# Layer 2 of a four-layer graph network: features turned by a transposing transfer, values of two heads in one job, norm squares and roots by ScalarE

### What does this kernel compute?

```python
def _gat_layer(h, mask, b):
    scores = jnp.einsum('...nd,...md->...nm', h, h)
    scores = jnp.where(mask, scores, NEG)
    attn = jax.nn.softmax(scores, axis=-1)
    return jnp.einsum('...nm,...md->...nd', attn, h) + b
...
h = jnp.einsum('bnc,hdc->bhnd', x, Wh)
out_h = _gat_layer(h, mask[None, None], bh[None, :, None, :])
cat = jnp.transpose(out_h, (0, 2, 1, 3)).reshape(B, N, H * D)
z = jax.nn.leaky_relu(cat, negative_slope=0.2)
h2 = jnp.einsum('bnk,dk->bnd', z, Wo)
out2 = _gat_layer(h2, mask[None], bo)
z2 = jax.nn.leaky_relu(out2, negative_slope=0.2)
mu = jnp.mean(z2, axis=-1, keepdims=True)
var = jnp.mean(jnp.square(z2 - mu), axis=-1, keepdims=True)
out = (z2 - mu) * jax.lax.rsqrt(var + LN_EPS) * gamma + beta
```

### What was edited?

The TensorE transposes of the features and their PSUM bank are gone. ScalarE copies the values into SBUF, for heads 0 and 1 or 2 and 3 at once from one matmul job with 128 columns, and rounds a unit's values to fp16 in one half of HL. GpSimd subtracts for the low half. One transposing transfer of 128 x 1024 fp16 writes the first copy of FA, and after it two plain transfers write the swapped one. Squares and, in the two norms of layer 2, the roots move from GpSimd to ScalarE for most graphs. The first `turn_heads` of a graph moves from jt 5 to jt 7.

```diff
-        hi = sb("hi", [P, 2, HALF], F16)
-        lo = sb("lo", [P, 2, HALF], F16)
+        HL = sb("HL", [P, 2, T, 2 * D], F16)
         sq = sb("sq", [P, TD])
-        v_by_pair = sb("v_pairs", [P, TD])
-        v_pairs = v_by_pair[:, :].rearrange("p (q h d) -> p h q d", q=T // 2, h=2)
+        v_plain = sb("v_plain", [P, T, 2, D])
...
-                sp.wait_ge(hi_made, u["n"] + 1)
-                for half in range(2):
-                    cols_of = slice(half * HALF, (half + 1) * HALF)
-                    own = slice(half * D, (half + 1) * D)
-                    sp.dma_start(FA[0:D, par, 0, cols_of], hi[own, par, :]).then_inc(moved, 16)
-                    sp.dma_start(FA[D:P, par, 1, cols_of], hi[own, par, :]).then_inc(moved, 16)
                 sp.wait_ge(lo_made, u["n"] + 1)
-                for half in range(2):
-                    cols_of = slice(half * HALF, (half + 1) * HALF)
-                    own = slice(half * D, (half + 1) * D)
-                    sp.dma_start(FA[D:P, par, 0, cols_of], lo[own, par, :]).then_inc(moved, 16)
-                    sp.dma_start(FA[0:D, par, 1, cols_of], lo[own, par, :]).then_inc(moved, 16)
+                sp.dma_start_transpose(out=FA[:, par, 0, :].rearrange("p (t n) -> p t n", t=T),
+                                       in_=HL[:, par, :, :].rearrange("p t n -> p (t n)")).then_inc(stacked[par], 16)
+                sp.wait_ge(stacked[par], 16 * (u["n"] // 2 + 1))
+                sp.dma_start(FA[0:D, par, 1, :], FA[D:P, par, 0, :]).then_inc(features_in[par], 16)
+                sp.dma_start(FA[D:P, par, 1, :], FA[0:D, par, 0, :]).then_inc(features_in[par], 16)
...
+                if layer == 0 or b >= B - 2:
+                    pool.wait_ge(st_squared, 2 * n + 1)
+                    pool.tensor_tensor(sx, sx, sx, ALU.mult).then_inc(st_squared, 1)
...
-                pool.tensor_tensor(halves_of(V[:, u["n"] % 3, :, 1:D + 1]), v_pairs, halves_of(chans(bias)), ALU.add)\
+                pool.tensor_tensor(V[:, u["n"] % 3, :, 1:D + 1], plain_of(u), chans(bias), ALU.add)\
...
+            def feature_rest(u):
+
+                par = buf_of(u)
+                pool.wait_ge(v_copied, u["n"] + 1)
+                pool.wait_ge(hi_made, u["n"] + 1)
+                pool.tensor_tensor(HL[:, par, :, D:2 * D], plain_of(u), HL[:, par, :, 0:D], ALU.subtract)\
+                    .then_inc(lo_made, 1)
...
             def dot_unit(u):
                 b = u["b"]
                 if after(u):
+                    feature_rest(after(u))
                     values(after(u))
...
             def values(u):
 
-                for half in range(2):
-                    k, at = AX_AT["V", u["n"], half]
-                    act.wait_ge(ax_full[k], at + 1)
-                wait(act, v_made, u["n"])
-                act.activation(v_pairs, V_FULL, ACT.Copy).then_inc(v_copied, 1)
-                act.activation(sq[:, :].rearrange("p (h n) -> p h n", h=2), AX_both[:, :, 0:T // 2 * D], ACT.Square)\
-                    .then_inc(sq_made, 1)
-                act.wait_ge(sq_made, u["n"] + 1)
+                if leads(u):
+                    for half in range(2):
+                        k, at = AX_AT["V", u["n"], half]
+                        act.wait_ge(ax_full[k], at + 1)
+                    wait(act, v_made, u["n"])
+                    wait(act, lo_made, u["n"])
+                    if u["kind"] == "out":
+                        act.activation(halves_of(plain_of(u)), V_FULL, ACT.Copy).then_inc(v_copied, 1)
+                    else:
+                        act.activation(v_plain[:, :, :, :].rearrange("p t s d -> p (t s d)"),
+                                       AX_both[:, :, :].rearrange("p h n -> p (h n)"), ACT.Copy).then_inc(v_copied, 2)
                 act.wait_ge(v_copied, u["n"] + 1)
-                for k in range(2):
-                    act.sem_inc(ax_free[k], 1)
-
-            def features(u):
-
-                k, at = AX_AT["F", u["n"]]
-                act.wait_ge(ax_full[k], at + 1)
                 if u["n"] >= 2:
-                    act.wait_ge(features_in[buf_of(u)], moved_by(UNITS[u["n"] - 2]))
-                act.activation(hi[:, buf_of(u), :], AX[k][:, :], ACT.Copy).then_inc(hi_made, 1)
+                    act.wait_ge(stacked[buf_of(u)], 16 * (u["n"] // 2))
+                act.activation(HL[:, buf_of(u), :, 0:D], plain_of(u), ACT.Copy).then_inc(hi_made, 1)
+                if leads(u):
+                    for k in range(2):
+                        act.sem_inc(ax_free[k], 1)
+
+            def squares(u):
+                act.activation(tiles(sq[:, :]), plain_of(u), ACT.Square).then_inc(sq_made, 1)
+
+            def ln_squares(b):
+                n = B + b
+                act.wait_ge(ln_pool, 4 * n + 1)
+                act.activation(ln_sq[:, :], ln_xc[:, :], ACT.Square).then_inc(ln_pool, 1)
+
+            def ln_root(b):
+                act.wait_ge(ln_dve, ln_dve_at(2, b) + 3)
+                act.activation(ln_ve[:, :], ln_var[:, :], ACT.Ln, bias=eps_c[:, :], scale=1.0 / D).then_inc(ln_dve, 1)
+                act.wait_ge(ln_dve, ln_dve_at(2, b) + 4)
+                act.activation(ln_rstd[:, :], ln_ve[:, :], ACT.Exp, scale=-0.5).then_inc(ln_pool, 1)
+
+            def stat_squares(b):
+                n, sx = EARLY + b, st_x[:, (EARLY + b) % 2, :]
+                act.wait_ge(st_squared, 2 * n + 1)
+                act.activation(sx, sx, ACT.Square).then_inc(st_squared, 1)
+
+            def out_squares(n):
+                act.wait_ge(on_pool, 6 * n + 1)
+                act.activation(ln_sq[:, :], on_xc[:, :], ACT.Square).then_inc(on_pool, 1)
+
+            def out_root(n):
+                act.wait_ge(on_dve, 4 * n + 3)
+                act.activation(on_ve[:, :], on_var[:, :], ACT.Ln, bias=eps_c[:, :], scale=1.0 / D).then_inc(on_dve, 1)
+                act.wait_ge(on_dve, 4 * n + 4)
+                act.activation(on_rstd[:, :], on_ve[:, :], ACT.Exp, scale=-0.5).then_inc(on_pool, 1)
 
             def turned(b, chunk):
 
@@ -1116,19 +1160,29 @@
                     values(after(u))
                 if jt == LAG - 1 and 0 < u["n"] < LAST["n"]:
                     sums(UNITS[u["n"] - 1])
-                if jt == LAG - 1 and after(u):
-                    features(after(u))
+                if jt == 1 and after(u):
+                    squares(after(u))
+                if jt == 2 and is_head(u, 1) and b + 1 < B:
+                    ln_squares(b + 1)
+                if jt == 1 and is_head(UNITS[u["n"] - 1], 1) and u["n"] > 0 and b_of(u) + 1 < B:
+                    ln_root(b_of(u) + 1)
...
+                if jt == 3 and is_head(u, 2) and b > 1:
+                    stat_squares(b - 2)
+                if jt == 1 and is_head(u, 3) and 0 < b < B - 1:
+                    out_squares(b - 1)
+                if jt == 5 and is_head(u, 3) and 0 < b < B - 1:
+                    out_root(b - 1)
                 if jt == 6 and is_head(u, 0) and b > 0:
                     turned(b - 1, 1)
                 if jt == 6 and is_head(u, 2) and b + 1 < B:
                     turned_norm(b + 1)
-                if jt == 6 and is_head(u, 3):
+                if jt == 7 and is_head(u, 3):
                     turned(b, 0)
...
-            def feature_rest(u):
-
-                k, at = AX_AT["F", u["n"]]
-                par = buf_of(u)
-                dve.wait_ge(hi_made, u["n"] + 1)
-                dve.tensor_tensor(lo[:, par, :], AX[k][:, :], hi[:, par, :], ALU.subtract).then_inc(lo_made, 1)
-                dve.wait_ge(lo_made, u["n"] + 1)
-                dve.sem_inc(ax_free[k], 1)
...
                 n, out_unit = u["n"], u["kind"] == "out"
+                if not leads(u):
+                    return
...
+                width = D if out_unit else 2 * D
...
-                                    rows, w = node_tiles(u["b"], t, half, c), wh[half * D:(half + 1) * D, u["h"], :]
-                                last = pe.matmul(AX[half][c * CUT:(c + 1) * CUT, t * D:(t + 1) * D], rows, w,
+                                    rows = node_tiles(u["b"], t, half, c)
+                                    w = wh[half * D:(half + 1) * D, u["h"]:u["h"] + 2, :].rearrange("p h d -> p (h d)")
+                                last = pe.matmul(AX[half][c * CUT:(c + 1) * CUT, t * width:(t + 1) * width], rows, w,
                                                  start=(i == 0), stop=(i == chunks[-1]), skip_group_check=True)
                         if t == T // 2 - 1:
                             last.then_inc(ax_full[half], 1)
-
-            def features(u):
-                pe.wait_ge(v_copied, u["n"] + 1)
-                k = take_bank(AX_AT["F", u["n"]])
-                for q in range(T // 2):
-                    last = pe.transpose(AX[k][:, q * P:(q + 1) * P], v_by_pair[:, q * P:(q + 1) * P], ident[:, :])
-                last.then_inc(ax_full[k], 1)
...
-                if jt == LAG - 1 and after(u):
-                    features(after(u))
```

(109 more changed lines are left out.)

### What did one profiled run look like?

The page is one execution under the profiler, slowest core; times in us unless marked ns, Lnnn a source line. Parts: engine busy times, 40 slices in busy tenths (PEclk is TensorE's granted clock), DMA queues, the critical chain, the costliest instruction groups (busy, mean ns, idle before and its releaser), DMA issues.

```text
span 1995.1 us, 95063 instructions
## 1 busy us (share of the span) xinstructions
PE 1904.9 (95%) x43624; PEld 1563.2 (78%) x43624; DVE 1623.2 (81%) x1975; ACT 1243.6 (62%) x1886; POOL 1013.7 (51%) x742
## 2 busy tenths in 40 slices
PE   8998899999999999999999999999999999989998
PEld 6787799977777777777777777777777777767887
DVE  6999999567787878778787878788778877767998
ACT  5887676246666666666666666666666666654342
POOL 6676899432345444444544444553445454253653
PEclk7999999999999999999999999999999999999999
DMA  7000000011111111111111111111111111101111
GB/s 182 4 4 4 3 2 3 2 34 35 35 34 34 32 33 33 30 35 34 35 35 32 35 28 35 33 34 35 34 34 29 34 31 33 35 13 25 25 25 35
DMA packets 88255, 61.24 MB, mean 31 GB/s; under 512 B 45616, under 2 KB 86832, under 8 KB 87856
## 3 DMA queue, kind: packets, MB, share of 16 engines
q1 hardware_dynamic: 85632, 54.57, 11.2%
q10 hardware_dynamic: 2224, 0.59, 0.1%
HBM read 8.98 MB, written 4.19 MB: 7 GB/s over the span
## 4 chain that ended last, share of the span: by engine, by line
PE 69%; DVE 15%; ACT 5%; POOL 5%; issue 2%; DMA 2%; SPq 1%; ACTq 0%; POOLq 0%; DVEq 0%
PE ACC L1638 29%; PE S L1819 22%; PE S L1798 8%; DVE ring L1412 6%; PE AX L1862 3%; DVE ring L1266 2%; PE AX L1871 2%; PE AX L1839 2%; POOL sp_log L788 1%; POOL ln_sq L791 1%; DMA FA<-lo 1%; ACT ring L1066 1%; PE AX L1618 1%; DVE score L1421 1%; PE S L1695 1%
## 5 line engine op out<-in xcount | busy, mean ns | idle before, releaser
L1638 PEld LDWEIGHTS ACC<-V,ring 128*64 128x64 f32 x28672 | 953.5, 138 | 180.5 <-DVE ring L1266 34.0
L1412 DVE TENSOR_TENSOR ring<-ring,mask_self_t 128x1024 f32<-128x1024 f32 x640 | 822.1, 1287 | 270.0 <-ACT ring L1066 261.3
L1638 PE MATMUL ACC<-V,ring 128*64 128x65 f32 x28672 | 972.6, 223 | 29.7 <-DVE ring L1266 12.3
L1066 ACT ACTIVATE ring<-S,dot_bias 128x1024 f32<-128x1024 f32 x640 | 713.4, 1115 | 420.3 <-PE S L1819 384.4
L1819 PE MATMUL S<-FA 128*64 128x512 f16 x5120 | 666.5, 382 | 7.5 <-DMA FA<-lo 7.5
L1819 PEld LDWEIGHTS S<-FA 128*64 128x64 f16 x5120 | 253.3, 110 | 168.6 <-ACT ring L1066 15.9
L1266 DVE SCALAR_TENSOR_TENSOR ring<-S,pair_q,mask_t 128x1024 f32<-128x1024 f32 x256 | 315.1, 1272 | 15.1 <-DVE f_max L1278 4.6
L804 POOL TENSOR_TENSOR EV_both<-score,recip 128x512 f32<-128x512 f32 x64 | 115.4, 1803 | 222.3 <-DVE score L1421 222.2
L797 POOL TENSOR_TENSOR V<-v_pairs,bh_bc 128x512 f32<-128x512 f32 x64 | 95.4, 1490 | 164.9 <-ACT v_pairs L1086 164.9
L1798 PE MATMUL S<-parts,mask_t 128*128 128x128 bf16 x3072 | 172.0, 219 | 1.6 <-DVE o L1401 1.4
L1798 PEld LDWEIGHTS S<-parts,mask_t 128*128 128x128 bf16 x3072 | 171.6, 98 | 1.8 <-issue 1.8
(11 more groups left out here) (134 smaller groups left out, 2078.9 us busy)
## 6 DMA issues: line engine op xcount, KB each, us to landing
FA<-hi SPq DMA_DIRECT2D x320, 64.0 KB, 2.0
FA<-lo SPq DMA_DIRECT2D x320, 64.0 KB, 2.0
X<-in_x SPq DMA_DIRECT2D x16, 256.0 KB, 5.0
ring<-in_adj SPq DMA_DIRECT2D x8, 512.0 KB, 8.4
out_x<-X SPq DMA_DIRECT2D x16, 256.0 KB, 2.6
wh<-in_wh_t ACTq DMA_DIRECT2D x2, 64.0 KB, 6.5
bh_bc<-in_bh ACTq DMA_DIRECT2D x1, 128.0 KB, 9.7
w_gat<-in_w_gat ACTq DMA_DIRECT2D x4, 16.0 KB, 3.7
```

Of the source, the lines that this page charges most:

```text
L1066: act.activation(ring[:, jt, :], S[jt % 2][:, :], ACT.Exp, bias=dot_bias[:, n % 2:n % 2 + 1])\
L1412: dve.tensor_tensor(ring[:, jt, :], ring[:, jt, :], mask_self_t[:, jt, :], ALU.mult)\
L1638: last = pe.matmul(acc_of(t)[rows, :], ring[:, jt, t * P + c * CUT:t * P + (c + 1) * CUT], values, start=(jt == 0 and t % 4 == 0), stop=(j ...
```

### How long did it take before?

| | |
|---|---|
| median of 3 runs | 1996.92 us (1996.67 to 1997.26) |
| profiled execution | 1996.86 us, span 1995.1 us |
| TensorE busy, whole span | 1904.9 us (95%) |
| VectorE, ScalarE, GpSimd busy | 1623.2, 1243.6, 1013.7 us |
| busy in each 100 us of 860 to 1560 us (layer 2), mean | TensorE 97.45, VectorE 79.84, ScalarE 66.25, GpSimd 46.66 us |
| granted TensorE clock, same stretch | 1.00 in each of the seven parts |
| FA<-hi, FA<-lo | 320 transfers each, 64 KB, 2.0 us from issue to landing |
| GpSimd: power for ln_rstd, square of st_x, subtraction for ln_xc | 2490, 1924 and 1344 ns each |

### Faster or slower?

The edit saved 2.7% of the run time.

The changed kernel takes 1942.91 us (1941.99 to 1943.63), against 1996.8 us before: a ratio of 0.973, 95% interval 0.9713 to 0.9747, or 54 us less.

The account below looks back on a forecast made before the run. The prediction took TensorE, busy for 97% of the stretch, to bound layer 2. It summed 1997 - 48 - 20 - 5 = 1924 us, added 6 us for a late transposing transfer, and predicted 1930 us, range 1905 to 1990.

Parts of the forecast that it names:

- Removing the transposes gives about 48 us of TensorE's time: TensorE, layer 2: the feature transposes' turn, some 0.6 us in each of 80 units, is all on the path.
- ScalarE's added work, less than 1 us a unit, has little of it on the path: Squares and roots moved from GpSimd give ScalarE, at 66%, under 1 us a unit, little of it on the path.
- Moving the head transposes behind VectorE's reading gives back most of 22.7 us: First head transposes at jt 7 follow VectorE's reading of their bank; counted as 20 us saved.
- The waits for the low halves, 7.5 us, may vanish: TensorE's waits for the low halves, 7.5 us in all, may go as well.
- The joint values save 5 us: Values of two heads in one job: 32 pairs save at most 0.6 us each, perhaps nothing; counted as 5 us.
- The transposing transfer takes 4.5 us and is late in some units, 6 us: New transfer chain: 3 to 6 us available, 4.5 us assumed for the transposing transfer; lateness adds 6 us.
- the 8 us that would have made the kernel slower: Transposing transfer takes 8 us, first scores wait some 2 us in 80 units, about 2085 us; slower overall had chance 0.20.
- savings put at 73 us: The forecast's gains in layer 2: 48 us feature transposes, 20 us head transposes' wait, 5 us joint values.

### Why the prediction came near in its sum and was wrong in some of its steps

**The main cause.** The kernel is 54 us faster because TensorE, which sets the pace of layer 2, lost work and waits worth about 95 us and met a new wait of about 42 us. The 95 us are the four feature transposes of each unit (0.69 us each time, 55 us), the joint values (10 us) and two waits (30 us). The new wait is for ScalarE's copy of a finished unit's sums out of the single PSUM tile that the next unit sums into. With only that copy put ahead of one exponential beside the joint values, the kernel took 1914.58 us in place of 1942.91; with GpSimd's values made earlier, which the profile names as the releaser, it stayed at 1944.68.

**Removing the transposes gives about 48 us of TensorE's time.** Right in kind, too small: the turn of 0.59 us was counted, the 0.10 us by which the sums ahead of it are longer was not, so it is 55 us. But the forecast took it all as gain. In the kernel before, the transposes stood just ahead of the first sums and gave ScalarE time to empty the tile (copy from 1210.29 to 1210.88, sums at 1211.3); without them TensorE gets there before ScalarE has copied. With four transposes put back in their place in the changed kernel, the time rose only by 22 us, to 1964.95.

**ScalarE's added work, less than 1 us a unit, has little of it on the path.** This is the step that failed. ScalarE's share, 66% and then 71%, was read as room. What counts is one moment. In one unit beside the joint values ScalarE waits for a longer TensorE job (1.10 us), then copies 1024 columns (1.02 us), rounds (0.63 us), squares (0.62 us) and takes a square of a norm that was GpSimd's (0.61 us), all around its exponentials, and begins the copy of the sums 5.95 us after the values start; before it was 4.6 us. TensorE stood for 1.04 or 1.13 us in 28 such units, for 0.61 us in the three that have no moved square or root ahead of the copy, and for about 0.2 us in most units without joint values. By that comparison the moved squares and roots, the very work that the step speaks of, cost 0.43 to 0.52 us in each of the 28, some 13 us of the 42; no run moved them alone. The Trainium skill, in "Perfetto Trace Analysis" under "Optimization Strategy", says that the same gap repeating on the engine that should be saturated can mean too few buffers for the next tile. The trace agrees as far as it goes: the gap of 0.2 us recurs at 43 changes of unit, and the sums have one tile; a second tile wasn't tried.

**Moving the head transposes behind VectorE's reading gives back most of 22.7 us.** The waits went, but the move earned half. With it undone the kernel took 1954.19 us, 11 us more, and waited 0.7 us fifteen times where it had been 1.7 us fourteen times. The rest came from the other edits, which left VectorE less to do ahead of that reading; no run separates them.

**The waits for the low halves, 7.5 us, may vanish.** They did; no wait of TensorE for a transfer is left in the layer.

**The joint values save 5 us.** About 10 us on TensorE, by turns of 0.62 us for one head and 1.03 us for two. Through ScalarE they also lengthen the wait above: with no moved norm job in the way it is 0.61 us beside joint values and about 0.2 us elsewhere, so about 0.4 us in each of 31 units, 13 us, which is more than they saved until the copy was put forward.

**The transposing transfer takes 4.5 us and is late in some units, 6 us.** It takes 3.0 us in the median, and TensorE never waits for it; the 8 us that would have made the kernel slower did not come. Its 256 KB (128 x 1024 of 2 bytes) land nearly as fast as the plain 256 KB of the output, 2.6 us. The Trainium skill, in "Advanced Engine Details and Errata" under "X-Bar Transpose (TRN2)", calls transposing transfers as fast as regular ones; this trace agrees within 0.4 us.

So 1930 us came near 1942.9 us with two errors that partly cancel: savings put at 73 us that were 95, and a new wait of 42 us in place of 6 us for the transfer. That the total was off by only 13 us is in part luck.

### What carries over to other kernels?

Work taken off the pacing engine just ahead of a hand-over (here one PSUM tile that another engine must empty first) may have been hiding that hand-over: before counting it as gain, compare when the other side is ready with when the pacing engine would now arrive. When work moves to an engine with spare share, look at which of its later jobs that work delays, and put the job that frees a buffer ahead of those that have slack. And when two events end within 0.02 us of each other, as V and the copy did, the name in the view of waits is a guess: move one of them and see.

### What did the runs show that was not expected?

VectorE got no lighter although a subtraction of 0.68 us went from each unit: its busy time rose from 1623.2 to 1629.6 us, because the masked multiply grew from 1287 to 1409 ns in the mean (640 times, 75 us). GpSimd's values with the bias grew from a median of 1277 to 2252 ns at the same time. The two engines now meet more often, and the later of the two is held up:
```profile
1206.38 1.22 DVE L1466 TENSOR_TENSOR ring<-ring,mask_self_t 128x1024 f32<-128x1024 f32 x1
...
1206.55 1.95 POOL L793 TENSOR_TENSOR sp_log<-relu_z,on_mean 128x512 f32<-128x512 f32 x1 [5.76 <-DVE on_mean L1500]
...
1208.05 1.53 DVE L1466 TENSOR_TENSOR ring<-ring,mask_self_t 128x1024 f32<-128x1024 f32 x1 [0.46 <-ACT ring L1082]
...
1210.79 1.16 POOL L811 TENSOR_TENSOR HL<-v_plain,HL 128x512 f16<-128x512 f32 x1 [2.30 <-ACT HL L1112]
...
1211.69 1.35 DVE L1466 TENSOR_TENSOR ring<-ring,mask_self_t 128x1024 f32<-128x1024 f32 x1 [2.11 <-ACT ring L1082]
1211.91 2.26 POOL L803 TENSOR_TENSOR V<-v_plain,bh_bc 128x512 f32<-128x512 f32 x1
...
1213.74 1.50 DVE L1466 TENSOR_TENSOR ring<-ring,mask_self_t 128x1024 f32<-128x1024 f32 x1
```
The multiply of 1206.38 started while GpSimd was idle and took 1.22 us, although GpSimd ran beside it from 1206.55 on. Those of 1208.05, 1211.69 and 1213.74 started when a GpSimd job had 0.45, 0.26 and 0.43 us to go, and took 0.31, 0.13 and 0.28 us longer than 1.22 us: each time all but about 0.14 us of what the other had left. The values at 1211.91 started with 1.13 us of a multiply to go and took 2.26 us; with the values made ahead of the low halves, one that started beside no multiply took 1.28 us. In the whole trace 300 multiplies started while GpSimd was idle, and none of them took more than 1.23 us. The Trainium skill, in "SBUF — State Buffer" under "SBUF: two separate sides", describes a port pair that these two engines share and that the one which starts first, here a VectorE job with two SBUF inputs or a GpSimd job that reads SBUF, locks for its whole instruction, while the other is blocked. This trace agrees to about 0.15 us. GpSimd's powers of 128x8 in the kernel before are an exception: 42 multiplies that started beside one, with 0.5 to 1.4 us of it to go, took 1.22 or 1.23 us. None of TensorE's waits in layer 2 is put down to these multiplies, so it cost no time that shows there.
